# A two-block kernel on one core: the recurrence spread over a whole step and ended in the next one, k and v projected pair by pair, x streamed through a ring

## What was changed

- The eight pairs start at slots 8, 16, 23, 30, 37, 45, 52, 60 of a step of 60 slots: the last pair starts in slot 0 of the next step, and the last events of the pair before it lie there too. A step therefore holds three images in the recurrence and attention, and each engine's code takes the older image's slots (slot + PERIOD) ahead of the younger one's. In the step without attention, the own pairs start at 8, 16, 21, 26, 31, 37, 44, 51.
- k and v of a pair are projected in the two slots before it, through two PSUM banks where there were four. Their SBUF planes alternate by half an image. The weights and the bias of r are kept apart from those of k and v and made in slot 20.
- The second group norm is spread over slots 0 to 5, with a bank of the q, k ring; the p scan of a pair comes one slot after its q scan.
- Each group of taps of v runs in four parts in four slots.
- x is loaded three times: twice in pieces of two chunks through a ring of four (for the statistics, read in slots 10, 17, 27, 33, and for the split), and once whole into xs, which holds two images. The split lies in slots 47 to 57, before in 53 to 59.
- The loop holds two steps and runs twice.

```diff
-UNIT_SLOT = [2, 3, 15, 16]
-TAP_SLOT = [8, 21]
-
-RING = [item for i in range(NQ) for item in [("q", i)] + [("v", u) for u in range(UNITS) if UNIT_SLOT[u] == i]]
-
-
-
-BESIDE = dict(pairs=[4, 8, 15, 20, 25, 30, 36, 41], max=0, exp=3, scan=6, den=7, y=8, r=8, gate=9,
+PERIOD = SLOTS + 1
+UNIT_SLOT = [7, 8, 19, 20]
+TAP_SLOT = [11, 25]
+TAP_PARTS = 4
+PROJ = 3
+
+
+BESIDE = dict(pairs=[8, 16, 23, 30, 37, 45, 52, 60], max=0, exp=3, scan=6, sums=7, den=7, y=8, r=8, gate=9,
               centre=10, square=11, var=12, rstd=13, norm=13, wo=14, last=15)
-ALONE = dict(pairs=[4, 9, 14, 19, 24, 30, 37, 44], max=0, exp=3, scan=6, den=7, y=8, r=8, gate=9,
+ALONE = dict(pairs=[8, 16, 21, 26, 31, 37, 44, 51], max=0, exp=3, scan=6, sums=7, den=7, y=8, r=8, gate=9,
              centre=10, square=11, var=12, rstd=13, norm=13, wo=14, last=15)
 
 
 def slots_of(b0, times):
...
 ATT = dict(norms=34, logits=35, softmax=36, factors=37, taps=37, matrices=38, largest=39, split=40)
-LOAD_OUT, LOAD_MID = BESIDE["pairs"][HALF], store_slots(BESIDE)[0] + 1
-STATS_OUT, STATS_MID = 43, 50
-MEAN_SLOT, VAR_SLOT = 51, 52
-SPLIT_SLOT = 53
+GN2 = dict(stats=0, mean=1, spread=2, var=2, scale=3, bias=4, copied=5, r=20)
+STREAM = 2
+STATS_SLOT = [10, 17, 27, 33]
+LOAD_SLOT = [2, 4, 12, 19, 29, 35, 49, 52]
+KEEP_SLOT = 22
...
@@ -250,18 +290,30 @@
 
         def xslot(b, chunk, n=1):
 
-            c0 = HALF // 2
-            if c0 <= chunk < c0 + HALF:
-                o = (b % 2) * (HALF * CHUNK) + (chunk - c0) * CHUNK
-            else:
-                o = (b % 3) * (HALF * CHUNK) + (2 * HALF + (chunk if chunk < c0 else chunk - HALF)) * CHUNK
-            return xs[:, bass.ds(o, n * CHUNK)]
+            o = (b.parity * NCH + chunk) * CHUNK
+            return xs[:, o:o + n * CHUNK]
+
+        def xin(b, chunk):
+
+            if not before(b):
+                return xslot(b, chunk)
+            o = chunk % (2 * STREAM) * CHUNK
+            return xst[:, o:o + CHUNK]
+
+        def st_value(b, n):
+
+            return 16 * (NCH // STREAM * (b - 1) + n // 2 + 1)
 
         def chunk_of(j, d):
             return j if d == 0 else NCH - 1 - j
 
-        def kslice(which, chunk, d):
-            v = kv[:, which, chunk * CHUNK:(chunk + 1) * CHUNK]
+        def kplane(b, which, chunk):
+
...
+                sp.dma_start(xslot(b, c0, n), chunks(x, b, c0, n)).then_inc(x_in[k], 16)
+
+            def load_stream(b, n):
+
+                first = n % (NCH // STREAM) * STREAM
+                if n < 2:
+                    sp.wait_ge(x_hi_ready, NCH * b - STREAM * (1 - n))
+                elif n < NCH // STREAM + 2:
+                    sp.wait_ge(stats_done[0], NCH * b + STREAM * (n - 1))
+                else:
+                    sp.wait_ge(x_hi_ready, NCH * b + STREAM * (n - NCH // STREAM - 1))
+                sp.dma_start(xst[:, n % 2 * STREAM * CHUNK:(n % 2 + 1) * STREAM * CHUNK],
+                             chunks(x, b, first, STREAM)).then_inc(st_in[n % 2], 16)
+
+            def load_kept(b, older):
+
+                if older is not None:
+                    for s in stored:
+                        sp.wait_ge(s, 16 * (b - 1))
+                for h in range(2):
+                    sp.dma_start(xslot(b, h * HALF, HALF), chunks(x, b, h * HALF, HALF)).then_inc(keep_in[h], 16)
...
@@ -445,12 +521,14 @@
 
                 chunk, which = ORDER[n // 2], n % 2
                 if n == 0:
-                    pe.wait_ge(kvr_ready, b + 1)
-                if n == 3:
-                    pe.wait_ge(bias_sb, b + 1)
-                if n >= 4:
-                    pe.wait_ge(kv_evac, 2 * NCH * b + n - 3)
-                pe.matmul(bank[4 + n % 4][0:C, :], kvr_scaled[:, which * C:(which + 1) * C], xslot(b, chunk),
+                    pe.wait_ge(kvr_ready, 2 * b + 1)
+                if n < 2 and before(b):
+                    pe.wait_ge(ln_var, NCH * b - 3 + n)
+                if n >= 2:
+                    pe.wait_ge(kv_evac, 2 * NCH * b + n - 1)
+                if n in (4, 5) and before(b):
+                    pe.wait_ge(ln_var, NCH * b - 5 + n)
+                pe.matmul(bank[4 + n % 2][0:C, :], kvr_scaled[:, which * C:(which + 1) * C], xslot(b, chunk),
                           start=True, stop=True).then_inc(kv_proj, 1)
 
...
@@ -568,21 +648,24 @@
                     for d in range(2):
                         n = lnu(b, j, d)
                         if j == HALF:
+                            pe.wait_ge(kvr_ready, 2 * b + 2)
                             pe.wait_ge(kv_evac, 2 * NCH * (b + 1))
                         else:
                             pe.wait_ge(ln_var, n - 1)
+                        if j == PAIRS - 1 and nxt is not None:
+                            pe.wait_ge(kv_evac, 2 * NCH * nxt + 3 + d)
                         pe.matmul(bank[4 + d][0:C, :], kvr_scaled[:, QK:QK + C], xslot(b, chunk_of(j, d)),
                                   start=True, stop=True).then_inc(r_proj, 1)
 
-            def step(b0, b1, bn):
...
@@ -595,21 +678,23 @@
                                 out_chunk(b0, CSLOT.index(slot - half), half)
                         attention(b0, slot)
                     if b1 is not None:
-                        if slot == GN2_MEAN:
-                            if before(b1):
-                                pe.wait_ge(fin, NCH * b1)
+                        if slot == GN2["mean"]:
+                            pe.wait_ge(x1_ready, NCH * (b1 + 1))
                             group_mean(1, b1)
-                        if slot == GN2_VAR:
+                        if slot == GN2["var"]:
                             group_var(1, b1)
-                        if slot == KV_SLOT:
+                        if slot == GN2["bias"]:
                             pe.wait_ge(G[1]["b"], b1 + 1)
                             for g in range(3):
                                 mm = pe.matmul(GN_BANK[1][0:C, 4 + g:5 + g], kvrT[:, g * C:(g + 1) * C],
                                                gn[1][:, 7:8], start=True, stop=True)
                             mm.then_inc(bias_ps, 1)
-                        if KV_SLOT <= slot < KV_SLOT + NCH // 2:
-                            for n in range(4):
-                                project_kv(b1, 4 * (slot - KV_SLOT) + n)
+                        for n in range(2 * NCH):
+                            if slot == times["pairs"][n // 4] - 2 + n % 4 // 2:
+                                project_kv(b1, n)
+                    if b2 is not None:
+                        recurrence(b2, slot + PERIOD, BESIDE, b1)
+                    if b1 is not None:
                         recurrence(b1, slot, times)
                     if bn is not None:
...
             def evacuate_kv(b, n):
                 if n == 0:
                     act.wait_ge(bias_sb, b + 1)
-                    if before(b):
-                        act.wait_ge(y_ready, unit(b, 0, 0))
+                if before(b):
+                    act.wait_ge(ev_ready, unit(b, 0, 0) - 2 * (PAIRS - 1 - n // 4 - HALF))
                 chunk, which = ORDER[n // 2], n % 2
                 act.wait_ge(kv_proj, 2 * NCH * b + n + 1)
-                act.activation(kv[:, which, chunk * CHUNK:(chunk + 1) * CHUNK], bank[4 + n % 4][0:C, :], ACT.Identity,
+                act.activation(kplane(b, which, chunk), bank[4 + n % 2][0:C, :], ACT.Identity,
                                bias=kvr_bias[:, which:which + 1]).then_inc(kv_evac, 1)
...
@@ -782,25 +872,30 @@
                             evacuate_qk(b0, slot)
                         attention(b0, slot)
                     if b1 is not None:
-                        if KV_SLOT <= slot < KV_SLOT + NCH // 2:
-                            for n in range(4):
-                                evacuate_kv(b1, 4 * (slot - KV_SLOT) + n)
+                        for n in range(2 * NCH):
+                            if slot == times["pairs"][n // 4] - 1 + n % 4 // 2:
+                                evacuate_kv(b1, n)
+                    if b2 is not None:
...
+            def kv_weights(b):
 
                 if before(b):
-                    dve.wait_ge(r_proj, NCH * b)
-                dve.tensor_scalar(kvr_scaled[:], kvrT, gn[1][:, 6:7], None, ALU.mult).then_inc(kvr_ready, 1)
+                    dve.wait_ge(kv_proj, 2 * NCH * b)
+                dve.tensor_scalar(kvr_scaled[:, 0:QK], kvrT[:, 0:QK], gn[1][:, 6:7], None, ALU.mult).then_inc(kvr_ready, 1)
+
+            def copy_bias(b):
                 dve.wait_ge(bias_ps, b + 1)
-                dve.tensor_copy(kvr_bias[:, 0:3], GN_BANK[1][0:C, 4:7]).then_inc(bias_sb, 1)
+                if before(b):
+                    dve.wait_ge(kv_evac, 2 * NCH * b)
+                dve.tensor_copy(kvr_bias[:, 0:2], GN_BANK[1][0:C, 4:6])
+                dve.tensor_copy(kvr_bias[:, 3:4], GN_BANK[1][0:C, 6:7]).then_inc(bias_sb, 1)
+
...
+            def r_weights(b):
+
+                if before(b):
+                    dve.wait_ge(gate_ready, NCH * b)
```

(156 more changed lines are left out.)

149 lines of the change are left out of this document (84 added, 65 removed).

## What the kernel has to compute

```python
def block0(x):                       # channel attention
    q, k, v = split(dwconv3x3(conv1x1(gn(x), w_qkv)), 3)
    attn = softmax(einsum('bhds,bhes->bhde', l2norm(q), l2norm(k)) * temperature)
    out = conv1x1(attn @ v, w_proj)
    vf = dwconv3x3(conv1x1(out, w_kv))[second half]
    return conv1x1(attn @ vf, w_projf)

def wkv_scan(w, u, k, v):            # over the 4096 pixels of an image
    def step(carry, kv_t):
        p, q, o = carry
        no = maximum(o, u + kt)
        A, Bw = exp(o - no), exp(u + kt - no)
        y = (A * p + Bw * vt) / (A * q + Bw)
        no2 = maximum(w + o, kt)
        A2, B2 = exp(w + o - no2), exp(kt - no2)
        return (A2 * p + B2 * vt, A2 * q + B2, no2), y

def block1(x):
    k, v, r = xs @ Wk.T, xs @ Wv.T, xs @ Wr.T
    x_bi = 0.5 * (wkv_scan forward + wkv_scan backward)
    h = layernorm(sigmoid(r) * x_bi) * ln_g + ln_b
    return h @ Wo.T

x = x + block0(gn(x))                # gn: 32 groups of 3 channels
x = x + block1(gn(x))
```

## Where the time went without the edit

| | |
|---|---|
| time, median of 3 runs | 2087.6 us (2083.7 to 2087.61) |
| profiled execution, its own time | 2085.18 us |
| its span | 2082.9 us |
| PE busy | 1611.3 us, 77% |
| DVE busy | 1540.5 us, 74% |
| ACT busy | 1103.9 us, 53% |
| POOL busy | 43.4 us, 2% |
| mean granted TensorE clock | 0.887 |

### One profiled run, no edit

The page is one execution under the profiler, slowest core; times in us unless marked ns, Lnnn a source line. Parts: engine busy times, 40 slices in busy tenths (PEclk is TensorE's granted clock), DMA queues, the critical chain, the costliest instruction groups (busy, mean ns, idle before and its releaser), DMA issues.

```text
span 2082.9 us, 28640 instructions
## 1 busy us (share of the span) xinstructions
PE 1611.3 (77%) x9844; PEld 1085.4 (52%) x9844; DVE 1540.5 (74%) x2752; ACT 1103.9 (53%) x1906; POOL 43.4 (2%) x53
## 2 busy tenths in 40 slices
PE   0898877898779977888778987798778987796054
PEld 0885674457634675456744676346754567342011
DVE  5224698957977599856979579875898579774976
ACT  1312646646555556546555566554565565553564
POOL 4000000000000000000000000000000000000000
PEclk9999989999889989899989999899888998898556
DMA  3112000120001100220001200111002200010000
GB/s 81 40 33 60 24 26 11 49 57 9 24 24 40 54 9 24 59 58 8 24 11 49 59 9 24 27 50 41 9 24 59 57 9 9 14 31 15 0 0 30
DMA packets 35391, 64.72 MB, mean 31 GB/s; under 512 B 11040, under 2 KB 17984, under 8 KB 33600
## 3 DMA queue, kind: packets, MB, share of 16 engines
q1 hardware_dynamic: 35232, 62.71, 11.0%
HBM read 14.17 MB, written 12.58 MB: 13 GB/s over the span
## 4 chain that ended last, share of the span: by engine, by line
PE 35%; issue 27%; DVE 22%; ACT 13%; SPq 1%; DMA 1%; DVEq 0%; POOL 0%; ACTq 0%; POOLq 0%
PE bank L461 20%; PE bank L453 5%; ACT bx L770 3%; ACT ax L771 3%; PE bank L503 3%; DVE q_run L1091 2%; DVE ex L1098 2%; DVE p_run L1102 2%; ACT bx L774 2%; DVE bx L1094 2%; DVE v_acc L923 2%; ACT ax L775 2%; PE bank L574 1%; DVE p_run L1107 1%; DVE q_run L1096 1%
## 5 line engine op out<-in xcount | busy, mean ns | idle before, releaser
L461 PE MATMUL bank<-wq_a,x_a 128*128 128x192 f16 (+1 forms) x2376 | 453.7, 259 | 36.8 <-DVE cols L1202 30.0
L461 PE MATMUL bank<-wq_b,x_b 128*128 128x192 f16 (+1 forms) x2376 | 453.0, 259 | 0.0
L677 ACT ACTIVATE qkT<-bank,pix_mask 128x192 f32<-128x192 f32 (+1 forms) x264 | 105.9, 414 | 341.6 <-PE bank L461 341.6
L461 PEld LDWEIGHTS bank<-wq_a,x_a 128*128 128x128 f16 (+1 forms) x2376 | 248.7, 105 | 50.5 <-DVE cols L1202 30.1
L503 PE MATMUL bank<-qkT 128*96 128x192 f32 x528 | 143.6, 355 | 145.0 <-ACT qkT L677 145.0
L461 PEld LDWEIGHTS bank<-wq_b,x_b 128*128 128x128 f16 (+1 forms) x2376 | 247.5, 104 | 11.7 <-issue 9.3
L461 PE MATMUL bank<-v_a,a_a 128*96 128x512 f16 x576 | 225.8, 392 | 0.0
L461 PE MATMUL bank<-v_b,a_b 128*96 128x512 f16 x576 | 224.0, 389 | 0.0
L565 PE MATMUL bank<-hbuf,par 96*96 96x512 f32 x128 | 90.0, 842 | 161.5 <-DVE hbuf L1049 101.0
L1091 DVE TENSOR_TENSOR_SCAN q_run<-ax,q_run,bx 96x512 f32<-96x512 f32 x128 | 158.8, 1270 | 19.7 <-ACT ax L775 19.0
L1123 DVE TENSOR_TENSOR_SCAN o_run<-cols,o_run,kv 96x512 f32<-96x512 f32 x128 | 157.2, 1268 | 0.0
(11 more groups left out here) (161 smaller groups left out, 2998.7 us busy)
## 6 DMA issues: line engine op xcount, KB each, us to landing
x_b<-x_a SPq DMA_DIRECT2D x32, 195.0 KB, 2.5
x_c<-low SPq DMA_DIRECT2D x96, 65.0 KB, 2.0
xs<-x SPq DMA_DIRECT2D x8, 768.0 KB, 5.3
xs<-x SPq DMA_DIRECT2D x16, 384.0 KB, 4.5
out<-xs SPq DMA_DIRECT2D x8, 768.0 KB, 4.3
out<-xs SPq DMA_DIRECT2D x16, 384.0 KB, 4.0
v_b<-v_a SPq DMA_DIRECT2D x16, 195.0 KB, 2.5
v_c<-low SPq DMA_DIRECT2D x48, 65.0 KB, 2.0
```

What stands on the lines that cost most here:

```text
L461: mm = pe.matmul(dst, stationary, moving, start=(i == 0), stop=(i == n - 1))
L677: act.activation(qkT[0:m, i % QRING, :], QBANK[RING.index(("q", i)) % 3][0:m, 0:QK], ACT.Copy, scale=pix_mask[0:m, i:i + 1]).then_inc(qk_e ...
```

## Forecast, written ahead of the run

No single engine was taken as the limit; about 43 us of a 242.8 us middle step went to mutual PE and DVE waits. Sum: 2087.6 - 149 (steps) + 9 (final step) = 1948 us, range 1890 to 2025 us.

## On the chip

Run time went up by 4.4%.

The changed kernel takes 2177.2 us (2176.6 to 2178.8) where the one before takes 2085.7 us in the same comparison: ratio 1.0441, interval 1.0427 to 1.0455. It is 91.5 us slower.

The account below looks back on a forecast made before the run.

Parts of the forecast that it names:

- About half of the 43 us of mutual waits goes, and a step falls to 221 us: Middle step of 242.8 us: even spacing frees about half of the 43 us PE and DVE wait on each other.
- The first step, without the carried pair, falls by 26 us: First step with both blocks: lacking the carried pair, it was to get 26 us shorter.
- The final step grows by 9 us: Final step, 190.9 us: carried work adds near 25 us, the 16 projections (16.9 us) mostly hidden, net 9 us longer.
- The two banks and the projection pair by pair make new waits: Rival: new waits cancel those removed, steps stay at 243 us, final step adds 25 us, 2115 us; slower 0.11.
- The second and third loads of x cost nothing: Extra loads of x lie beside a DMA share of 0.06 to 0.18 and were to add no time.

## Looking back

### Why the prediction was wrong

The main cause of the measured outcome is the spreading of the eight recurrence pairs over the whole step, with the last one carried into the next. With all k and v made at once, a kernel with the rest of the change and close pairs took 2076.9 us, and one with spread pairs 2172.7 us: 96 us, as much as the whole loss of 91.5 us. Of these, 12.5 us lie in each of the five full steps (239.4 against 251.9 us) and 27 us in the final step (193.0 against 220.2 us). A full step runs from one image's second group norm to the next image's, with attention beside the recurrence. The two kernels also differ in the PSUM banks and slots of these projections (four banks and slots 5 to 8 against two banks and slots 6 and 7). That difference was not tried alone. What speaks against it as the cause: in the whole run of the spread kernel TensorE stood idle only 2.7 us before these projections, and the first step, which has it too but has no carried pair yet and so less work, is 5.7 us shorter in that kernel. The even spacing and the carrying were not tried one without the other.

Point by point:

- **About half of the 43 us of mutual waits goes, and a step falls to 221 us.** This step failed, and it is the one that turned the sign. The sum took the time in which TensorE stands idle in a step (PE 200 us and DVE 190 us busy in 243 us) as a reserve that an even schedule frees. The mean full step went from 241.7 to 250.5 us. The load did move as meant, but the waits moved too. Nor were the 43 us all waits of TensorE and VectorE on each other: in the first part of a step (the q, k projection) TensorE stood 20.5 us for ScalarE, which copies q and k out (L677, after the change L767), and only in the second part, 22 us, for VectorE. Each line gives who waited, what released it, the total, the number of waits and the longest. TensorE's waits in one step before the change, first part and second part:

```profile
PE bank L503 <- ACT qkT L677: 20.5, 6, 6.3
...
PE bank L565 <- DVE xs L1036: 9.2, 2, 5.1
PE bank L543 <- DVE xn_m L975: 8.2, 1, 8.2
PE bank L437 <- DVE gn L867: 3.0, 1, 3.0
```

  and in one step of the changed kernel:

```profile
PE bank L583 <- ACT qkT L767: 6.5, 4, 2.2
PE bank L531 <- ACT kv L757: 4.7, 4, 1.4
...
PE bank L539 <- DVE xs L1134: 13.5, 3, 7.6
PE bank L539 <- DVE low L1124: 11.3, 2, 10.1
PE bank L513 <- DVE gn L963: 5.7, 1, 5.7
PE bank L518 <- DVE gn L970: 3.3, 1, 3.3
```

  So the idle time of TensorE in the first part fell from 20.5 to 12.4 us, but the part is no shorter, as TensorE has about as much more work in it. In the second part it has 8 us less work and stands idle 36.6 us, where it was 22.4 us, and all of the 36.6 us are waits for VectorE: these 14 us outweigh what the first part gained. Clock and work do not explain the loss of a full step: TensorE is busy 200.4 us in a mean full step before and 200.5 us after, at a granted clock of 0.91 both times. VectorE for its part stands idle longer at the start of the step, where little of its work is placed:

```profile
DVE sq L1160 <- ACT sq L819: 12.5, 2, 6.4
DVE kvr_bias L1005 <- PE bank L689: 8.1, 1, 8.1
```

  L1160 is its multiplication by the 1/std of the layer norm, L1005 its copy of the bias of k and v. In the whole first part VectorE's idle time went from 20 to 29 us. That it misses just this time later is argued, not shown.

- **Why VectorE is late in the second part.** Its timeline around one such wait:

```profile
1147.16 0.68 DVE L1145 BATCH_NORM_STATS2 stats<-xs 96x6 f32<-96x512 f32 x1
...
1148.00 2.45 DVE L1208 TENSOR_TENSOR_SCAN q_run<-ax,q_run,bx 96x512 f32<-96x512 f32 x2
...
1155.89 2.45 DVE L1221 TENSOR_TENSOR_SCAN p_run<-ax,p_run,bx 96x512 f32<-96x512 f32 x2
...
1161.99 1.26 DVE L1252 TENSOR_TENSOR dk<-kv,o_run 96x512 f32<-96x512 f32 x2
1163.18 0.74 DVE L1134 SCALAR_TENSOR_TENSOR xs<-bank,att,xs 96x512 f32<-96x512 f32 x1
```

  From 1147.8 to 1163.2 us the scans and products of one pair, one split, two final sums and the maximum of the next pair follow each other without a gap, and the read that frees TensorE's bank (L1134) stands behind them; TensorE had waited 7.6 us when it went on at 1164.05 us. Evenly spaced starts are not evenly spaced work: with seven or eight slots between pairs the q scan, the p scan and the next maximum fall in neighbouring slots. The Trainium skill, Trainium Architecture — The Big Picture, section Inside one NeuronCore, says that each engine runs its own instruction stream and that they synchronize only through semaphores. The trace agrees so far: TensorE stood 7.6 us with its bank full while VectorE was at the recurrence of another image. That this collision costs the 9 us of a step was tested and does not hold as a remedy: with the maximum one slot later the kernel took 2202.2 us, and with three such collisions taken apart at once (the maximum and the multiplication by the 1/std each one slot later, the splits of x at the end of the step) 2177.6 us, the waits being back at other engines. Shown is that the spread schedule costs 12.5 us a full step; which order of events inside it would not, stays open.

- **The first step, without the carried pair, falls by 26 us.** It fell by 6.3 us. It is the only stage with a gain, and the gain is less than the work that left it: VectorE is busy 170.8 us there and was 189.9 us, TensorE 183.4 us and was 196.5 us. So VectorE's idle time grew by 13 us even here, where no pair is carried in.

- **The final step grows by 9 us.** It grew by 41 us. The sum had 25 us for the carried work and took 16 us off for projections of k and v that would be hidden. VectorE's busy time grew by 18.6 us, less than the 25 us, but its idle time by 22 us. Its longest waits there:

```profile
DVE sq L1160 <- ACT sq L819: 40.6, 6, 11.2
DVE o_run L1239 <- ACT kv L757: 19.5, 2, 10.2
```

  Before, these were 24.1 and 7.1 us. The 16 projections, 16.9 us on the chain before, were not hidden by being made pair by pair; this made the final step longer: 203.1 against 193.0 us with close pairs, 231.7 against 220.2 us with spread ones. So of the 41 us about 27 us go with the spreading and 11.5 us with the projections made pair by pair.

- **The two banks and the projection pair by pair make new waits**, named as the way to the slower side, was the right fear with the wrong share. In the spread kernel the projection pair by pair costs 4.5 us in all (2177.2 us, against 2172.7 us with all k and v made at once through the same two banks). With close pairs, pair by pair through two banks costs 166 us against at once through four (2243.2 against 2076.9 us), VectorE waiting 332 us for k. So each of the two was judged without the other: with the pairs spread, the projection pair by pair costs little. The time given for this side, 2115 us, was still 62 us too low: it held the step at 243 us and added 25 us for the final one, where a full step grew by 8.8 us and the final one by 41 us.

- **The second and third loads of x cost nothing.** Right: a kernel with the ring and the three loads, but with close pairs and all k and v made at once, took 0.9959 of the time before. DMA moves 84.7 MB where it moved 62.7 MB.

### What to carry to other kernels

Two engines that are each busy 80% of a step do not hold 20% to be taken. Here every engine goes through its queue in order, and evening the load moved the waits without shortening the step: TensorE's idle time fell by 8 us in one part of it and rose by 14 us in the other. Before spreading such work, ask of each long wait which instruction releases it, and what will stand before that instruction in its engine's queue afterwards. And work that is carried out of a pipelined step comes back dearer than it left: here 19 us of VectorE's work less made the first step 6.3 us shorter, and 18.6 us more made the final step 27 us longer (220.2 against 193.0 us, all k and v made at once in both).

### What the hardware showed that was not expected

A change of one or two slots in one event moved the whole kernel by far more than VectorE's work: the exponentials two slots earlier cost 134 us (2311.5 against 2177.2 us), the maximum one slot later 25 us, though VectorE's busy time stays within 4 us of 1539.0 us. TensorE's does not: it rises from 1623.2 to 1671.1 and 1650.1 us, while the mean granted clock falls from 0.884 to 0.851 and 0.875. So a part of what a shifted event costs shows as a slower TensorE and not as a wait.

In the final step the granted clock of TensorE is 0.61, and the same four matmul records took twice as long at one place as a few us later:

```profile
1953.47 3.70 PE L531 MATMUL bank<-xs,kvr_scaled 96*96 96x512 f32 x4 [2.72 <-ACT sq L816]
...
1959.74 1.88 PE L531 MATMUL bank<-xs,kvr_scaled 96*96 96x512 f32 x4
```

The granted clock is 0.50 in the stretch of the first row and 1.00 in that of the second, the lower and the upper of the two levels, 1.2 and 2.4 GHz. TensorE was busy 0.45 us of the 12 us up to 1942 us and 7.7 of the next 8 us, stood still 2.7 us before the first row, and worked without a pause from there to the rise. The Trainium skill, TensorE: Matmul & The Clock Gate, section What's actually happening, states that a gate sets the array's clock by how busy it has been recently; these rows agree. The mean of one record of the projections of k and v rose from 607 to 707 ns over the whole run. Only 6.0 of the 29.6 us that this makes lie in the final step (17.0 before, 23.0 us after); the rest lies in the steps with attention, and why these records are longer there is not shown. The clock explains little of the loss of 91.5 us: over the whole run it is 0.884 against 0.887, and TensorE is busy 11.9 us longer.
